# The passage from attention to recurrence: the last tile's work reordered, on a PSUM bank of its own, halved steps from step 60

**Profile.** The page is one execution under the profiler, slowest core; times in us unless marked ns, Lnnn a source line. Parts: engine busy times, 40 slices in busy tenths (PEclk is TensorE's granted clock), DMA queues, the critical chain, the costliest instruction groups (busy, mean ns, idle before and its releaser), DMA issues.

```text
span 556.1 us, 26674 instructions; the slowest of 8 cores (553.2 to 556.1 us)
## 1 busy us (share of the span) xinstructions
PE 504.3 (91%) x11041; PEld 437.4 (79%) x11041; DVE 460.3 (83%) x1694; ACT 358.3 (64%) x966; POOL 337.9 (61%) x401
## 2 busy tenths in 40 slices
PE   0598866899999999999999999999997999999993
PEld 0365434588888888888888888888896999999993
DVE  2878579989998998998998899899965787777775
ACT  0689545677777777777777777776774455555552
POOL 7256437898889889889889888988992000000000
PEclk9999968999999999999999999999999999999997
DMA  7920000000000000000000000000000221111111
GB/s 140 235 83 2 2 0 1 2 4 4 4 4 4 4 4 4 2 5 4 2 5 4 2 5 4 2 5 4 2 5 2 50 56 37 32 32 33 31 32 31
DMA packets 13005, 12.28 MB, mean 22 GB/s; under 512 B 2705, under 2 KB 12882, under 8 KB 12882
## 3 DMA queue, kind: packets, MB, share of 16 engines
q1 hardware_dynamic: 12450, 10.53, 8.6%
q10 hardware_dynamic: 432, 0.02, 0.0%
HBM read 6.34 MB, written 4.19 MB: 19 GB/s over the span
## 4 chain that ended last, share of the span: by engine, by line
PE 78%; DVE 10%; ACT 5%; issue 3%; POOL 1%; DVEq 0%; POOLq 0%; ACTq 0%
PE bank L1207 11%; PE bank L1221 11%; PE bank L1135 10%; PE bank L1200 9%; PE bank L1122 9%; PE bank L1275 6%; PE bank L1146 5%; PE bank L1154 4%; PE bank L1303 3%; DVE chunk_max L545 3%; PE bank L1169 2%; PE bank L1065 2%; PE bank L1175 1%; PE bank L1318 1%; ACT g_n L905 1%
## 5 line engine op out<-in xcount | busy, mean ns | idle before, releaser
L379 POOL TENSOR_TENSOR probs_lo<-probs 128x512 f16<-128x512 f32 x256 | 264.9, 1062 | 43.3 <-ACT probs L927 43.1
L545 DVE TENSOR_REDUCE chunk_max<-bank 128x1 f32<-128x512 f32 x256 | 174.0, 682 | 20.5 <-PE bank L1122 10.5
L927 ACT ACTIVATE probs<-bank 128x512 f32<-128x512 f32 x256 | 151.9, 595 | 22.2 <-PE bank L1135 21.2
L1122 PE MATMUL bank<-keys,queries 128*128 128x512 f16 x256 | 99.7, 390 | 6.2 <-DVE chunk_max L545 5.0
L1135 PE MATMUL bank<-queries,keys 128*128 128x128 f16 x1024 | 100.2, 221 | 1.6 <-ACT queries L921 1.6
L1221 PE MATMUL bank<-l_hi,U_lo 128*128 128x64 f16 x696 | 79.2, 193 | 0.0
L1221 PE MATMUL bank<-l_hi,U_hi 128*128 128x64 f16 x696 | 79.2, 193 | 0.0
L1221 PE MATMUL bank<-l_lo,U_hi 128*128 128x64 f16 x696 | 79.2, 193 | 0.0
L1221 PEld LDWEIGHTS bank<-l_lo,U_hi 128*128 128x128 f16 x696 | 62.6, 98 | 19.8
L1146 PE MATMUL bank<-vals,probs 128*128 128x66 f16 x1024 | 74.8, 195 | 0.2 <-ACT mix_q L931 0.2
L1221 PEld LDWEIGHTS bank<-l_hi,U_hi 128*128 128x128 f16 x696 | 64.5, 98 | 0.8
(11 more groups left out here) (212 smaller groups left out, 1436.2 us busy)
## 6 DMA issues: line engine op xcount, KB each, us to landing
x_all<-in_x_dram SPq DMA_DIRECT2D x16, 256.0 KB, 9.4
out_dram<-y_out SPq DMA_DIRECT2D x64, 64.0 KB, 2.1
V_raw<-in_L_ffn_V_i_dram SPq DMA_DIRECT2D x1, 256.0 KB, 8.8
U_raw<-in_L_ffn_U_i_dram SPq DMA_DIRECT2D x1, 256.0 KB, 8.3
V_raw<-in_L_ffn_V_c_dram SPq DMA_DIRECT2D x1, 256.0 KB, 7.5
U_raw<-in_L_ffn_U_c_dram SPq DMA_DIRECT2D x1, 256.0 KB, 7.7
V_raw<-in_L_ffn_V_o_dram SPq DMA_DIRECT2D x1, 256.0 KB, 6.9
U_raw<-in_L_ffn_U_o_dram SPq DMA_DIRECT2D x1, 256.0 KB, 6.4
```

The lines of the kernel that those rows point to most:

```text
L379: pool.tensor_tensor(probs_lo[:, k % PARTS, :], probs[:, k % FULL, :], probs_top[:, k % FULL, :], ALU.subtract).then_inc(low_done, 1)
L545: V.tensor_reduce(chunk_max[:, c:c + 1], peak_bank(u, c)[:, :], AX.X, ALU.max).then_inc(peak_read, 1)
L927: A.activation(probs[:, k % FULL, :], score_ps[k % 2][:, :], ACT.Exp, bias=LN_SHIFT, scale=score_scale).then_inc(exp_done, 1)
L1122: E.matmul(peak_bank(u, c)[:, :], queries[:, u * P:(u + 1) * P], keys[:, c * CH:(c + 1) * CH], start=True, stop=True).then_inc(peak_scored, 1)
```

**Timings so far.**

| what | us |
|---|---|
| median of 3 runs (range) | 558.8 (557.36 to 559.65) |
| the profiled execution: its time | 557.92 |
| its span on the slowest core (core 2) | 556.1 |
| spans of all cores | 553.2 to 556.1 |
| TensorE busy | 504.3 (91%) |
| VectorE busy | 460.3 (83%) |
| ScalarE busy | 358.3 (64%) |
| GpSimd busy | 337.9 (61%) |

**Computes.**

```python
# x: (8, 64, 64, 256), one image = 4096 tokens of 256 channels
n = _ln_c(x)                                   # layer norm of each token
q, k, v = relu(n @ Wq + bq), relu(n @ Wk + bk), relu(n @ Wv + bv)      # 32 wide
x = x + relu((softmax(q @ k.T) @ v) @ Wo + bo)
t = x                                          # the same 4096 tokens of an image, in order
l = _ln_t(t)
def step(h, c, l_t):                           # scanned over 4096 tokens
    i = sigmoid(l_t @ U_i + b_i + h @ V_i)
    g = tanh(l_t @ U_c + b_c + h @ V_c)
    o = sigmoid(l_t @ U_o + b_o + h @ V_o)
    c = h * c + i * g
    return o * tanh(c), c
out = t + scan(step)
```

**Change tried.**

- Tile 31 gets a PSUM bank of its own for its four uses (turned mix, projection, sum of the row, turned tokens): `score_ps[1]`, which the attention has left by then, in place of `misc`, which it shared with tile 30.
- TensorE: `turn_tokens(30)` moves from ahead of the last mixes to behind the products of step 58; the first 10 and then the other 14 of the 24 `inputs_ig` matmuls of steps 58 and 59 move between and behind the last mixes; `turn_mix(31)` moves ahead of step 58's state products; `inputs_o(29)` goes behind them.
- ScalarE: the copies of tile 31's mix and turned mix go ahead of `token_norm(30)` and step 58's gates; `token_high(30)` goes behind step 58.
- VectorE: `row_sums(31)` goes inside step 58, `token_low(30)` behind it.
- Halved steps begin at 60 and not at 62; the first output transpose comes behind step 62 and not 60. `inputs_ig(30)` is issued whole behind step 59, `inputs_ig(31)` and `inputs_o(31)` whole behind step 61.

```diff
-    FREE = KEPT + 4
-    FIRST_OUT = KEPT + 2
+    FREE = KEPT + 2
+    FIRST_OUT = KEPT + 4
...
+        def token_bank(a):
+
+            return score_ps[1] if a == TILES - 1 else misc
...
@@ VectorE (row_sums and token_low read token_bank(a) in place of misc)
             kept_low(KEPT - 1)
-            token_low(TILES - 2)
             for n in range(KEPT, STEPS):
                 if n >= FREE:
                     halved_step(n)
                 else:
                     cell_state(first, n)
+                    if n == KEPT:
+                        row_sums(TILES - 1)
                     first_hidden(n)
...
                 if n == KEPT:
-                    row_sums(TILES - 1)
                     attended_added(TILES - 1)
+                    token_low(TILES - 2)
                     token_stats(TILES - 1)
@@ ScalarE (copy_turned, attended_scaled, token_high read token_bank(a))
             cell_tanh(first, KEPT - 1, True)
+            copy_mix(TILES - 1)
+            copy_turned(TILES - 1)
             token_norm(TILES - 2)
-            token_high(TILES - 2)
-            copy_mix(TILES - 1)
             for n in range(KEPT, STEPS):
...
-                if n == KEPT:
-                    copy_turned(TILES - 1)
                 output_gate(first, n)
...
                 if n == KEPT:
                     attended_scaled(TILES - 1)
+                    token_high(TILES - 2)
                 if n == KEPT + 1:
                     token_norm(TILES - 1)
@@ TensorE
             def turn_mix(a):
                 pe.wait_ge(mix_copied, a + 1)
-                misc_free(mix_ready, a + 1)
-                E.transpose(misc[0:2 * VW, 0:P], mix_q[:, :], ident[:, :]).then_inc(mix_turned, 1)
+                if a == TILES - 1:
+                    pe.wait_ge(exp_done, CHUNKS * TILES)
+                else:
+                    misc_free(mix_ready, a + 1)
+                E.transpose(token_bank(a)[0:2 * VW, 0:P], mix_q[:, :], ident[:, :]).then_inc(mix_turned, 1)
...
             def turn_tokens(a):
                 pe.wait_ge(l_normed, a + 1)
-                misc_free(l_lo_done, a + 1)
+                if a == TILES - 1:
+                    pe.wait_ge(attended, a + 1)
+                else:
+                    misc_free(l_lo_done, a + 1)
...
             def turn_hidden(n, o):
 
                 a = output_tile(o)
+                if n == 1:
+                    pe.wait_ge(l_lo_done, TILES)
                 wait(pe, y_ready, n - 1)
...
                     mix_low(*divmod(CHUNKS * u + c - MIX_LAG, CHUNKS))
-                if (u, c) == (TILES - 1, CHUNKS - 1):
-                    inputs_ig(KEPT // PER)
...
-            turn_tokens(TILES - 2)
-            for c in range(CHUNKS - HIGH_LAG, CHUNKS):
-                mix_high(TILES - 1, c)
-            for c in range(CHUNKS - MIX_LAG, CHUNKS):
-                mix_low(TILES - 1, c)
-            inputs_o(KEPT // PER)
+            mix_high(TILES - 1, CHUNKS - 2)
+            mix_low(TILES - 1, CHUNKS - 2)
+            mix_high(TILES - 1, CHUNKS - 1)
+            inputs_ig(KEPT // PER, range(0, 10))
+            mix_low(TILES - 1, CHUNKS - 1)
+            inputs_ig(KEPT // PER, range(10, IG))
+            turn_mix(TILES - 1)
             for n in range(KEPT, STEPS):
...
                     state_products(first, n, t % 2, state_top(n - 1))
                 if n == KEPT:
-                    turn_mix(TILES - 1)
-                if n == FREE:
+                    project_out(TILES - 1)
+                if n in (KEPT, FREE):
                     inputs_o(t)
                 output_products(first, n, t % 2, state_top(n - 1))
                 if n == KEPT:
-                    project_out(TILES - 1)
+                    turn_tokens(TILES - 2)
                 for o in outputs_after(n):
                     turn_hidden(o, o)
-                if n == FREE - 2:
+                if n == FREE:
                     turn_tokens(TILES - 1)
                 elif n == FREE - 1:
                     inputs_ig(t + 1)
+                elif n == FREE + 1:
+                    inputs_ig(t + 1)
+                    inputs_o(t + 1)
+                elif n == KEPT:
+                    pass
                 elif n % PER == 0 and more:
                     inputs_ig(t + 1, range(0, EARLY))
                 elif more:
                     inputs_ig(t + 1, range(EARLY, IG))
                     inputs_o(t + 1)
```

More of the change, by code:

```diff
@@ L627, in row_sums @@
                 dve.wait_ge(projected, a + 1)
-                V.reciprocal(rsum[:, :], misc[:, 0:1]).then_inc(rsum_ready, 1)
+                V.reciprocal(rsum[:, :], token_bank(a)[:, 0:1]).then_inc(rsum_ready, 1)
             def attended_added(a):
@@ L642, in token_low @@
                 dve.wait_ge(l_hi_done, a + 1)
-                V.scalar_tensor_tensor(l_lo[:, :, a * P:(a + 1) * P], misc[:, 0:C].rearrange("p (k n) -> p k n", k=KC), TOKEN_SHIFT,
+                V.scalar_tensor_tensor(l_lo[:, :, a * P:(a + 1) * P], token_bank(a)[:, 0:C].rearrange("p (k n) -> p k n", k=KC), TOKEN_SHIFT,
                                        l_hi[:, :, a * P:(a + 1) * P], ALU.add, ALU.subtract).then_inc(l_lo_done, 1)
@@ L934, in copy_turned @@
                 act.wait_ge(mix_turned, a + 1)
-                A.activation(mix_t[:, :], misc[0:2 * VW, 0:P], ACT.Copy).then_inc(mix_ready, 1)
+                A.activation(mix_t[:, :], token_bank(a)[0:2 * VW, 0:P], ACT.Copy).then_inc(mix_ready, 1)
             def attended_scaled(a):
@@ L939, in attended_scaled @@
                 wait(act, t_ready, a)
-                A.activation(attn[:, :], misc[:, 1:C + 1], ACT.Relu, scale=rsum[:, :]).then_inc(attended, 1)
+                A.activation(attn[:, :], token_bank(a)[:, 1:C + 1], ACT.Relu, scale=rsum[:, :]).then_inc(attended, 1)
             def token_norm(a):
@@ L948, in token_high @@
                 act.wait_ge(l_turned, a + 1)
-                A.activation(l_hi[:, :, a * P:(a + 1) * P], misc[:, 0:C].rearrange("p (k n) -> p k n", k=KC),
+                A.activation(l_hi[:, :, a * P:(a + 1) * P], token_bank(a)[:, 0:C].rearrange("p (k n) -> p k n", k=KC),
                              ACT.Identity, bias=TOKEN_SHIFT).then_inc(l_hi_done, 1)
@@ L1159, in turn_mix @@
                 pe.wait_ge(mix_copied, a + 1)
-                misc_free(mix_ready, a + 1)
-                E.transpose(misc[0:2 * VW, 0:P], mix_q[:, :], ident[:, :]).then_inc(mix_turned, 1)
+                if a == TILES - 1:
[3 more added lines that the diff above has]
+                E.transpose(token_bank(a)[0:2 * VW, 0:P], mix_q[:, :], ident[:, :]).then_inc(mix_turned, 1)
             def project_out(a):
                 pe.wait_ge(mix_ready, a + 1)
-                misc_free(attended, a + 1)
+                if a < TILES - 1:
+                    misc_free(attended, a + 1)
                 if a == 0:
@@ L1168, in project_out @@
                     pe.wait_ge(wo_ready, 2)
-                E.matmul(misc[:, 0:C + 1], mix_t[:, :], Wo_x[:, :], start=True, stop=True).then_inc(projected, 1)
+                E.matmul(token_bank(a)[:, 0:C + 1], mix_t[:, :], Wo_x[:, :], start=True, stop=True).then_inc(projected, 1)
             def turn_tokens(a):
                 pe.wait_ge(l_normed, a + 1)
-                misc_free(l_lo_done, a + 1)
+                if a == TILES - 1:
+                    pe.wait_ge(attended, a + 1)
+                else:
+                    misc_free(l_lo_done, a + 1)
                 for c in range(KC):
-                    last = E.transpose(misc[:, c * P:(c + 1) * P], l_n[:, c * P:(c + 1) * P], ident[:, :])
+                    last = E.transpose(token_bank(a)[:, c * P:(c + 1) * P], l_n[:, c * P:(c + 1) * P], ident[:, :])
                 last.then_inc(l_turned, 1)
```

**Estimate beforehand.** The prediction took TensorE's 3.7 us of gaps ahead of step 62 as the cap, with dense work behind. Its terms, -1.8 - 0.67 + 0.5 = -2.0 us, gave 556.8 us, range 554.6 to 559.2.

**After the run.** Change in run time: -0.34%.

| what | before | changed |
|---|---|---|
| median, us (12 runs each) | 558.69 | 556.57 |
| ratio to before (95% interval) | | 0.9966 (0.9957 to 0.9976) |
| the profiled execution: its time | 557.92 | 557.39 |
| its span on the slowest core | 556.1 (core 2) | 555.3 (core 4) |
| start of the attention's last exp, slowest core | 415.93 | 416.91 |

The time fell by 0.34% (0.24 to 0.43%), or 1.9 us. Ratios are taken over undisturbed runs, so they can differ a little from the quotient of two medians.

A forecast was written before the change was run, and what follows sets the result against it.

The forecast's parts named there:

- a further gain of 0.1 us: From tile 31's norm to step 62: gates of step 60 about 1.7 us earlier, inputs ending 1.8 us ahead of 434.27.
- the gain is capped by the gaps of the passage, 3.7 us: From 417.62 us to 434.27, TensorE busy 12.95 of 16.65 us: only the 3.7 us of gaps can be won, all on the path.
- step 58's gates follow tile 30's norm directly and come 1.9 us earlier: Step 58: inputs fill the wait for GpSimd, so the gates run at an estimated 420.9 us instead of 422.78, or -1.9.
- tile 31's norm comes 1.7 us earlier: Tile 31's chain (sum, stats, roots, l_n) moves with step 58's gates; step 60's gates come about 1.7 us earlier.
- 0.4 us for it: Tile 31's chain: tile 30's token_high and token_low now stand inside, as does step 58's later output gate (+0.4).
- this norm holds step 60's gates as before: Step 60: l_n(31) still holds its gates, so they come about 1.7 us earlier.
- the halved steps 60 and 61 gain little: Steps 60 and 61: halving gains little on 2.6 us between gates, because 36 input products wait for the last token tile.
- the 36 input products behind the last token tile take 2.0 us: Behind step 61: 36 products at 0.67/12 take 2.0 us, ending near 432.5, 1.8 us ahead of 434.27.
- 0.67 us less and 0.5 us more work behind step 62: Step 62: 12 input products formerly behind it go ahead (-0.67); two output transposes of 0.25 us go behind it (+0.5).
- The way to the other side: Tile 31's l_n at 428.57 or later, 36 products hold step 62 to 434.5 or more: about 560.5 us; slower, chance 0.07.

**Why the prediction was right, and where its steps were off.**

**The main cause.** The kernel became 0.34% faster (558.69 to 556.57 us) mainly because TensorE no longer waits for tile 30's token norm while ready work stands behind the waiting instruction in its stream. Before, the transposes of tile 30's tokens were issued first and waited 1.3 us for `l_n` (GpSimd's last `probs_lo`, then three small root operations, then ScalarE); the last mixes, 12 input products and step 58's state products, all ready or nearly so, stood behind them, and step 58's gates stood behind those. In the kernel before (core 2):

```profile
420.48 0.44 PE L1175 MATMUL bank<-ident,l_n 128*128 128x128 f32 x2 [1.34 <-ACT l_n L945]
420.75 0.42 PE L1146 MATMUL bank<-vals,probs 128*128 128x66 f16 x8
421.01 0.35 PE L1154 MATMUL bank<-vals,probs_lo 128*128 128x33 f16 x8
```

With the new order the gates of step 58 start 4.51 us after the attention's last exp and not 6.84; tile 31's norm, which held step 60 before, starts at 10.44 and not 12.64; and the span ends 2.17 us earlier, counted from the same exp. Moving nothing but those transposes behind the mixes and the 12 input products, in the kernel before, brought the gates to 5.72 and the end 1.06 us forward, half of the gain. The new order and the new bank with halved steps only from step 62 gave all of it and a little more (2.51 us at the end); the earlier halves with the old order gave none (ratio 1.0002, 0.9987 to 1.0018; end 0.05 us later). The times alone do not show the half: the kernel with the one move measured a ratio of 0.9985 (0.9967 to 1.0003).

**The number came out closer than its steps.** Forecast were 556.8 us and 2.0 us less than before; measured were 556.57 us, 1.9 us less by the ratio and 2.17 us less counted from the last exp. On the way the forecast was 0.5 us short at tile 31's norm, and from there to step 62 it put a further gain of 0.1 us where 0.26 us was lost. That the two errors have opposite signs is luck.

The Trainium skill, "PSUM — Partial Sum Buffer", section "Engine vs sequencer instructions", states that matmuls start and complete in program order. The trace agrees: before, the last mixes follow the late transposes at once, without a wait of their own, and with the transposes moved behind them the 1.3 us wait is 0.2.

**That the gain is capped by the gaps of the passage, 3.7 us, and that all of it is kept: right.** TensorE's busy time in the passage stayed almost the same (12.95 and 12.85 us) and the gaps fell from 3.70 to 1.79 us. Behind the passage neither kernel has a gap until the last steps, and the 1.94 us won by step 62's last state product were 2.17 at the end.

**That step 58's gates follow tile 30's norm directly and come 1.9 us earlier: right in its mechanism, short by 0.4 us.** It was 2.33 us. `l_n` of tile 30 hardly moved (from 3.89 to 3.98 after the last exp) and the gates follow it without idle time; the estimate had allowed some 0.5 us between them for the copies and the state products. These had been put ahead of `l_n` or ran beside it: the copy of the turned mix starts 0.17 us before `l_n`, in the wait for the roots, and step 58's state products end at about the same time as `l_n`.

**That tile 31's norm comes 1.7 us earlier, because tile 30's splitting and the later output gate stand in its chain: right in kind, short by 0.5 us.** It was 2.20 us. Of the miss, 0.4 us comes from the gates. The rest is the lengthening of the chain from the gates to this norm. The prediction named 0.4 us for it, while its own 1.7 leaves room for 0.2 only (1.9 less 0.4 is 1.5), and it was 0.12: from the gates to this `l_n` it took 5.92 us for 5.80 before. Three things make it up. The output gate of step 58 did come to wait 1.15 us for TensorE, since 12 input products (0.67 us) and the projection (0.52 us) were put ahead of its own, so the step's tanh starts 0.64 us later behind the gates (1.71 us for 1.07). But the row sum, moved into the step, let ScalarE's `attn` follow that tanh at once, 1.91 us behind the gates and not 2.35. From `attn` to the norm it then took 4.02 us for 3.45, with the end of step 58's state on VectorE and the splitting of tile 30 in between.

**That this norm holds step 60's gates as before: wrong by a little.** In the changed kernel the gates wait 0.15 us longer than for the norm. They start 0.66 us behind its start, 0.51 before and 0.51 with whole steps 60 and 61, because TensorE's products of the first half end later. So the 2.20 us at the norm are 2.05 at the gates of step 60.

**That the halved steps 60 and 61 gain little: right in size, wrong in sign.** They cost a little. From the gates of step 60 to those of step 61 it took 2.67 us for 2.66 before. Against the same kernel with whole steps 60 and 61, `l_lo` of tile 31 was ready at 14.05 and not 13.50, step 62's last state product started at 16.85 and not 16.60, and the span ended 0.34 us later. The likeliest reason is TensorE's wait of 0.36 us, in the middle of step 60's products, for three semaphore increments of VectorE that open the second half's counts. Between the starts of the two products around it lie 0.55 us, and 0.17 with the switch at step 62, behind the 36 input products (0.55 in the kernel before, with 24 products there; 0.03 where nothing is waited for). What this wait costs was not tried by itself. The timed ratios of the two (0.9966, 0.9957 to 0.9976, and 0.9943, 0.9921 to 0.9964, from different sets of runs) don't separate them; the statement rests on the traces.

**That the 36 input products behind the last token tile take 2.0 us and end 1.8 us ahead of where step 62's first product was, with 0.67 us less and 0.5 us more work behind step 62: right.** They took 2.01 us and ended at 16.33. The mark of before, 434.27 us or 18.34 behind the last exp, is not step 62's first product but its ninth: eight had started from 433.50 on, and the ninth waited. Like is compared with like at the last state product of step 62, 1.94 us ahead. The further difference to the end of the span was -0.23 us, where 0.5 - 0.67 = -0.17 was put. The kernel with only the earlier halves shows the same sign: its last state product of step 62 was 0.26 us later than before and its end 0.05 us later, 0.21 us given back. At the end of the span the cores scatter over 0.7 us, so that these two tenths agree with the term and do not measure it.

**The way to the other side, that tile 31's tokens come no earlier, the 36 products hold step 62 to 434.5 us and the time is 560.5: did not come,** but its first half is what happened to the earlier halves with the old order: `l_n` of tile 31 at 12.64 as before, and the 36 products ended 18.54 us after the last exp, which is 434.5 on the clock of the kernel before. The end was 0.05 us later, not 1.7: a hold to 434.5 is 0.2 us beyond 434.27, and nothing in the prediction gives the other 1.5 us of the 560.5.

**The bank.** A PSUM bank of its own for tile 31 is worth 0.3 to 0.4 us: with the shared one the transposes of tile 30's tokens wait 1.0 us for `attn` of tile 31, tile 31's norm is at 10.72 for 10.44, step 62's last state product at 17.13 for 16.85, and the end at 138.54 for 138.13. It was not priced in the prediction.

**What stays open.** Of the 1.94 us won in the passage, 1.09 are the move and 0.28 the bank. The remaining 0.57 us, or 0.82 with the 0.25 that the earlier halves cost, is shared by the copies moved ahead of the norm, the split of the 24 input products around the last mix and the row sum inside the step; these were not tried one by one, and the parts need not add up. Nor was it tried to put the 12 input products ahead of step 58's state products again, against the 1.15 us wait of its output gate.

**What to carry to other kernels.**

Where one engine's stream has to wait for a long chain through others, look at what stands behind the waiting instruction and whether it is ready: here one line moved gave half of the gain of a long reordering. Where a stretch in which TensorE waits for other engines (latency-bound) is followed by one in which it has no gap (throughput-bound), price a reordering by the gaps of the latency-bound part, and expect the whole of it at the end if what follows has no gap; and put the change-over to a finer scheme (here the halved steps, which need three semaphore increments) where the engine that waits for it has a block of ready work: the two products around the wait start 0.55 us apart in the middle of step 60, and 0.17 behind 36 ready products. To see an effect of 0.1 to 0.4% in a trace, count from an event just ahead of the change on every core: the spans of two profiled executions differed by 0.8 us here, the distance from the last exp by 2.17.

**What the runs showed of the hardware.**

- Three semaphore increments on VectorE's own queue start 0.1 us apart (427.30, 427.40 and 427.49), the first 0.04 us behind the operation they follow, and TensorE goes on at 427.56: 0.3 us from the end of VectorE's work to TensorE's next matmul, as the chain of waits of the changed kernel (core 4) has it:

```profile
427.06 0.21 DVE hc L752
427.27 0.03 issue
427.30 0.02 DVEq L802
427.32 0.08 issue
427.40 0.02 DVEq L802
427.42 0.07 issue
427.49 0.03 DVEq L802
427.52 0.05 issue
427.56 0.64 PE bank L1286 x16
```

- Eight cores with their own semaphore-ordered streams repeat a stretch of 14 to 16 us to 0.02 us (the end of tile 31's `l_lo` lies at 14.04 to 14.06 on all cores of the changed kernel, at 16.01 to 16.03 before), while the moment at which they reach it spreads over 4 us, and in five of the six profiled executions the slowest core is the one that reached it last.
